# Projections of two 16-head attention stages in three F32R terms instead of fp32

**Profiler page.** One profiled execution on the slowest core, in us unless ns is written; L12 is line 12 of the kernel. 1 busy time (PEld: TensorE's weight loads), 2 busy tenths in 40 slices (PEclk: granted clock), 3 DMA queues, 4 the chain that ended last, 5 costly groups with the idle time before them and its releaser, 6 DMA issues. The chain is left out here.

```text
span 2151.3 us, 33838 instructions
## 1 busy us (share of the span) xinstructions
PE 1825.6 (85%) x11428; PEld 1152.2 (54%) x11428; DVE 1277.3 (59%) x2726; ACT 843.9 (39%) x1713; POOL 742.8 (35%) x960
## 2 busy tenths in 40 slices
PE   4899999998499999995787748988988898399997
PEld 2333333332288888884677624544544454177775
DVE  3777777775365555545777736554645455246665
ACT  1466766666322222222333313544544444212121
POOL 2232322221034334332211154443353422225556
PEclk8799999997699999997898967999989998679998
DMA  5543433440200000001111054422432240210000
GB/s 142 129 120 91 95 96 95 108 101 3 79 1 1 0 0 0 1 1 57 30 49 49 30 129 108 96 68 52 91 93 61 60 91 4 88 40 16 17 20 23
DMA packets 91369, 125.44 MB, mean 58 GB/s; under 512 B 13721, under 2 KB 45921, under 8 KB 91233
## 3 DMA queue, kind: packets, MB, share of 16 engines
q1 hardware_dynamic: 85088, 121.55, 22.7%
q0 software_dynamic: 6144, 2.12, 0.5%
HBM read 80.53 MB, written 42.99 MB: 57 GB/s over the span
## 5 line engine op out<-in xcount | busy, mean ns | idle before, releaser
L533 DVE TENSOR_REDUCE A_nm<-A_s 128x2 f32<-128x1024 f32 x256 | 309.5, 1223 | 117.7 <-PE A_s L347 117.3
L674 ACT ACTIVATE A_PT<-A_ring 128x512 f32<-128x512 f32 x512 | 278.0, 594 | 163.4 <-PE A_ring L364 160.5
L533 DVE TENSOR_REDUCE D_nm<-D_s 128x2 f32<-128x256 f32 (+3 forms) x256 | 207.1, 821 | 189.2 <-PE D_s L352 188.7
L674 ACT ACTIVATE D_PT<-D_ring 128x512 f32<-128x512 f32 (+1 forms) x384 | 181.2, 523 | 272.4 <-PE D_ring L372 270.9
L1242 DVE SCALAR_TENSOR_TENSOR all_X<-B_bank_d,B_gates,all_X 128x256 f32 (+1 forms) x160 | 77.0, 481 | 138.9 <-PE B_bank_d L82 137.0
L1386 POOL TENSOR_TENSOR B_acc_b<-B_acc_b,B_scaled 128x256 f32<-128x256 f32 x160 | 119.2, 745 | 115.9 <-ACT B_scaled L1330 108.6
L388 PE MATMUL A_av<-A_PT,A_V 128*17 128x512 f32 x1024 | 145.6, 642 | 0.2 <-ACT A_PT L674 0.2
L347 PEld LDWEIGHTS A_s<-A_KS,A_QS 48*128 48x128 f32 x512 | 50.8, 193 | 177.1 <-issue 124.8
L347 PE MATMUL D_s<-D_KS,D_QS 48*128 48x128 f32 (+3 forms) x512 | 112.2, 435 | 34.5 <-DVE D_nm L533 34.3
L347 PE MATMUL A_s<-A_KS,A_QS 48*128 48x512 f32 x512 | 134.1, 519 | 6.9 <-DVE A_nm L533 6.9
L364 PE MATMUL A_ring<-A_QS,A_KS 50*128 50x512 f32 x512 | 117.0, 447 | 24.2 <-ACT A_PT L674 18.8
(11 more groups left out here) (313 smaller groups left out, 4256.0 us busy)
## 6 DMA issues: line engine op xcount, KB each, us to landing
A_QS<-A_scratch_q SPq DMA_DIRECT2D x32, 256.0 KB, 3.5
A_KS<-A_scratch_k SPq DMA_DIRECT2D x32, 256.0 KB, 6.7
D_QS<-D_scratch_q SPq DMA_DIRECT2D x32, 256.0 KB, 3.6
D_KS<-D_scratch_k SPq DMA_DIRECT2D x32, 256.0 KB, 6.4
all_X<-in_x_dram SPq DMA_DIRECT2D x8, 512.0 KB, 7.5
A_c_t<-in_ctxT_dram SPq DMA_DIRECT2D x8, 512.0 KB, 8.3
A_scratch_q<-A_q_hi SPq DMA_DIRECT2D x16, 256.0 KB
A_scratch_q<-A_q_lo SPq DMA_DIRECT2D x16, 256.0 KB
```

What stands on the lines that cost most here:

```text
L533: dve.tensor_reduce(nm[:, G % 2, :].rearrange("p (e u) -> p e u", e=2)[:, :, u], s_ps[:, i % 2, :, 0:n], axis=AX.X, op=ALU.max, negate=Tru ...
L674: act.activation(PT[:, 2 * u + e, 0:n], ring[:, bank_of[key], 0:n], ACT.Exp, scale=DH ** -0.5).then_inc(act_took, 1)
```

**Starting point.**

| | before |
|---|---|
| median of 3 runs | 2163.96 us (2163.41 to 2178.2) |
| the profiled execution: own time, span | 2153.02 us, 2151.3 us |
| TensorE, VectorE, ScalarE, GpSimd busy | 85%, 59%, 39%, 35% of the span |
| stage A, 54 to 540 us: TensorE, VectorE, ScalarE, GpSimd busy | 448.02, 355.71, 317.21, 132.07 of 486 us |
| stage D, 1300 to 1740 us: the same | 382.27, 231.93, 201.31, 191.80 of 440 us |
| D: VectorE at L585 (`first_norm`) waits for `D_yrstd` | 45.0 us in 6 waits, longest 8.2 |
| GpSimd, copy of 128 x 512 into F32R (L717) | 0.61 us |
| TensorE, stage C, start to start of F32R matmuls with 256 columns | 0.11 to 0.13 us |
| stage D, g3 of a batch: start of the first piece of q0 (L422) | 1486.87 us |

**Computes.**

```python
# stage A: q from the normalised x, k and v from a context
qp = relu(einsum('bnd,od->bno', q, Wq)); kp = relu(einsum('bnd,od->bno', k, Wk)); vp = relu(einsum('bnd,od->bno', v, Wv))
E = NORM * einsum('bqhd,bkhd->bhqk', qh, kh)          # 16 heads of 16
out = einsum('bhqk,bkhd->bqhd', softmax(E), vh)
# stage D: q and k from rope(x), v from x
q = (q_in @ Wq.T + bq).reshape(B, S, H, D); k = (k_in @ Wk.T + bk)...; v = (v_in @ Wv.T + bv)...
attn = softmax(where(causal, einsum('bqhd,bkhd->bhqk', q, k) * scale, -inf))
x1 = layer_norm(x + einsum('bhqk,bkhd->bqhd', attn, v) @ out_proj_w.T + out_proj_b)
```

**Patch.** The weights, the normalised x and (A only) the context are split into a high and a low part in F32R. ScalarE and VectorE split the weights once per stage, and TensorE waits for them before its first transpose. GpSimd splits x and the context for every batch (a copy and a subtraction of 128 x 1024 each). The projections of q and k, and of v in A, are three products of the parts: six F32R matmuls where two fp32 ones were. v and the output projection in D stay fp32.

```diff
+        split_w = "qk" if layer1 else "qkv"
+            def three(out, lhs, rhs, piece, pieces):
+                terms = [(0, 0, c) for c in range(KC)] + [(1, 0, c) for c in range(KC)] + [(0, 1, c) for c in range(KC)]
+                size = len(terms) // pieces
+                for j in range(size * piece, size * (piece + 1)):
+                    a, r, c = terms[j]
+                    made = pe.matmul(out, lhs[a](c), rhs[r](c), start=j == 0, stop=j == len(terms) - 1, skip_group_check=True)
+                return made
...
                     if kind == "q" or layer1:
-                        taken(pe, ("xT1", b))
-                        src = x_t
+                        pe.wait_ge(x_split, b + 1)
+                        hi_of, lo_of = x_hi, x_lo
                     else:
-                        pe.wait_ge(c_in[b % 2], 16 * (b // 2 + 1))
-                        src = c_t[b % 2]
-                    made = pe.matmul(out, w[kind][:, piece, i * P:(i + 1) * P], src[:, piece, :], start=piece == 0, stop=piece == KC - 1, skip_group_check=True)
+                        pe.wait_ge(c_split, b + 1)
+                        hi_of, lo_of = c_hi, c_lo
+                    cut = slice(i * P, (i + 1) * P)
+                    made = three(out, (lambda c: w_hi[kind][:, c, cut], lambda c: w_lo[kind][:, c, cut]),
+                                 (lambda c: hi_of[:, c, :], lambda c: lo_of[:, c, :]), piece, pieces)
...
             pe.wait_ge(w_in, 16 * len(names))
+            pe.wait_ge(w_split, len(split_w))
...
+            def split_x(b):
+                taken(pool, ("xT1", b))
+                if b:
+                    ready(pool, ("k1" if layer1 else "q1", b - 1))
+                pool.tensor_copy(x_hi[:], x_t[:]).then_inc(x_hi_made, 1)
+                pool.wait_ge(x_hi_made, b + 1)
+                pool.tensor_tensor(x_lo[:], x_t[:], x_hi[:].bitcast(F32), ALU.subtract).then_inc(x_split, 1)
+
+            def split_c(b):
...
+            split_x(0)
+            if not layer1:
+                split_c(0)
             for h in range(2):
                 for n in "qk":
                     split(n, 0, h)
             rstd_of(1)
             if layer1:
                 rotate_even(1)
+            split_x(1)
+            if not layer1:
+                split_c(1)
             set_ones(1)
...
                 if G + 1 < GROUPS:
                     bounce_out(G + 1)
...
+                if g == 2 and not layer1 and b + 2 < NB:
+                    split_x(b + 2)
                 if g == 3 and b + 2 < NB:
+                    if layer1:
+                        split_x(b + 2)
                     split("q", b + 2, 0)
                 if G + 1 < GROUPS:
                     bounce_in(G + 1)
...
+                if not layer1 and g == 2 and b + 2 < NB:
+                    split_c(b + 2)
```

More of the change, by code:

```diff
@@ L102, in mha_phase @@
         w = {n: k.sb(f"w{n}", [P, KC, D]) for n in names}
+        split_w = "qk" if layer1 else "qkv"
+        w_hi = {n: k.sb(f"w{n}_hi", [P, KC, D], F32R) for n in split_w}
+        w_lo = {n: k.sb(f"w{n}_lo", [P, KC, D], F32R) for n in split_w}
         x_t = k.sb("x_t", [P, KC, S])
+        x_hi, x_lo = k.sb("x_hi", [P, KC, S], F32R), k.sb("x_lo", [P, KC, S], F32R)
         raw = {n: k.sb(f"{n}_raw", [P, S]) for n in "qk"}
@@ L133, in mha_phase @@
             c_t = [k.sb(f"c_t{i}", [P, KC, S]) for i in range(2)]
+            c_hi, c_lo = k.sb("c_hi", [P, KC, S], F32R), k.sb("c_lo", [P, KC, S], F32R)
             xn = k.sb("xn", [P, TB, D])
@@ L150, in mha_phase @@
         hi_made, lo_made = sem("hi_made"), sem("lo_made")
+        w_hi_made, w_split, x_hi_made, x_split, c_hi_made, c_split = (sem(n) for n in ("w_hi_made", "w_split", "x_hi_made", "x_split", "c_hi_made", "c_split"))
         half_out, stack_in = [sem(f"half_out{h}") for h in range(2)], [sem(f"stack_in{h}") for h in range(2)]
@@ L320, in _ @@
                     load_x(b + 2)
-                    ready(sp, ("V1", b))
+                    sp.wait_ge(c_split, b + 1)
                     load_ctx(b + 2)
@@ L416, in project @@
                     if kind == "q" or layer1:
-                        taken(pe, ("xT1", b))
-                        src = x_t
-                    else:
-                        pe.wait_ge(c_in[b % 2], 16 * (b // 2 + 1))
-                        src = c_t[b % 2]
-                    made = pe.matmul(out, w[kind][:, piece, i * P:(i + 1) * P], src[:, piece, :], start=piece == 0, stop=piece == KC - 1, skip_group_check=True)
[L423 to L428, removed]
+                        pe.wait_ge(x_split, b + 1)
+                        hi_of, lo_of = x_hi, x_lo
+                    else:
+                        pe.wait_ge(c_split, b + 1)
[3 more added lines that the diff above has]
+                                 (lambda c: hi_of[:, c, :], lambda c: lo_of[:, c, :]), piece, pieces)
+                elif layer1:
+                    src, n = (c_t[0], "v") if kind == "V" else (o_t, "o")
+                    taken(pe, ("cT1" if kind == "V" else "oT1", b))
                     t = 2 * i + piece
@@ L431, in project @@
                         made = pe.matmul(out[:, piece * D:(piece + 1) * D], src[:, c, t * P:(t + 1) * P], w[n][:, c, :], start=c == 0, stop=c == KC - 1, skip_group_check=True)
+                else:
+                    pe.wait_ge(c_split, b + 1)
+                    cut = slice((2 * i + piece) * P, (2 * i + piece + 1) * P)
+                    made = three(out[:, piece * D:(piece + 1) * D], (lambda c: c_hi[:, c, cut], lambda c: c_lo[:, c, cut]),
+                                 (lambda c: w_hi["v"][:, c, :], lambda c: w_lo["v"][:, c, :]), 0, 1)
                 if piece == pieces - 1:
@@ L586, in first_norm, with weight_low @@
                 made.then_inc(y_normed, 1)
+            def weight_low():
+                for i, n in enumerate(split_w):
+                    dve.wait_ge(w_hi_made, i + 1)
+                    dve.tensor_tensor(w_lo[n][:], w[n][:], w_hi[n][:].bitcast(F32), ALU.subtract).then_inc(w_split, 1)
             def set_ones():
@@ L599, in _ @@
                 rotate_odd(0)
+            weight_low()
             if layer1:
@@ L657, in take @@
                 else:
+                    if kind == "xT" and i == 0 and b:
+                        act.wait_ge(x_split, b)
                     dst = {"xT": x_t, "cT": c_t[0], "oT": o_t if layer1 else None}[kind]
@@ L680, in copy_ot @@
                 act.activation(OT[:], av[:], ACT.Copy).then_inc(ot_copied, 1)
+            for i, n in enumerate(split_w):
+                act.wait_ge(w_in, 16 * len(names))
+                act.activation(w_hi[n][:], w[n][:], ACT.Copy).then_inc(w_hi_made, 1)
             if layer1:
@@ L719, in split @@
                 pool.tensor_tensor(lo[n][:], raw[n][:], hi[n][:].bitcast(F32), ALU.subtract).then_inc(lo_made, 1)
+            def split_x(b):
[6 more added lines that the diff above has]
+            def split_c(b):
+                pool.wait_ge(c_in[b % 2], 16 * (b // 2 + 1))
+                if b:
+                    ready(pool, ("V1", b - 1))
+                pool.tensor_copy(c_hi[:], c_t[b % 2][:]).then_inc(c_hi_made, 1)
+                pool.wait_ge(c_hi_made, b + 1)
+                pool.tensor_tensor(c_lo[:], c_t[b % 2][:], c_hi[:].bitcast(F32), ALU.subtract).then_inc(c_split, 1)
             def add_output(G):
```

**Outcome.** Run time went up by 2.3%.

The changed kernel takes 2215.4 us (2210.66 to 2217.57, 4 runs) where the kernel before takes 2163.68: ratio 1.0226, interval 1.0172 to 1.0279. It is slower, by some 52 us or 1.7 to 2.8%. The profiled execution took 2217.57 us, its span 2215.5.

What follows compares the result with a forecast made beforehand. The prediction took TensorE to bound stage A and most of D. Projections saved 23 us, waits in D added 23, prologues 12 in A and 7 in D: +19 us, so 2183 us, range 2158 to 2208.

Steps and rivals of the forecast that it cites:

- TensorE's wait for GpSimd's split of x in stage D: Stage D, g3: q0 needs GpSimd's split and starts 3.9 us later, TensorE standing still; six batches, 23 us.
- D's steady part: Stage D's batches after its prologue: 23 us of waits against 7 us counted as saved by the projections, +16 us.
- A's steady part: Stage A after its prologue: 48 projections save 16 us; GpSimd has room for the splits, which add 0 us.
- the prologues: Starts of stages A and D: splits ahead of the first projections add 12 us in A and 7 in D.
- the rival: Stage D: wait for yrstd covers much of GpSimd's splits, projections at the lower clock save twice as much; 2148 us.
- the delay runs on through yrstd: Stage D, g3: VectorE already waits 8.19 us for the chain behind q0, so the 3.9 us isn't made up.
- the saving of 23 us: Projections in A and D: 0.34 us less each for 512 columns, 16 us in A and 7 counted in D.

**Why the prediction was wrong.**

The measured 2215.4 us lie above the forecast range of 2158 to 2208; the forecast was 2183. The direction was right (+19 forecast, +52 measured). The step that failed is the price of TensorE's wait for GpSimd's split of x in stage D: the place of the wait was named, but it was counted at its own length of 3.9 us a batch, and the low clock behind it was left out. By term, D's steady part was forecast at +16 us and came to +44, A's steady part at -16 and came to some -4, the prologues at +19 and came to some +11.

- **That GpSimd's split of x in stage D holds TensorE ahead of the projection q0: right.** Forecast was a wait of 3.9 us in six batches; the trace of the changed kernel has waits of 3.8. With the split and the transposes ahead of it moved one group earlier, all other work kept, the kernel took 2179.6 us instead of 2215.4. With the wait kept and the products back in fp32 it took 2216.6. So the wait makes most of the loss, the products don't.
- **That this wait costs its own length, 23 us: wrong, and the largest of the misses.** With the change undone in D alone the kernel took 2165.3 us, so D costs 50 us, 6 of them in its prologue. In the traces TensorE's idle time in D grew by 19 to 20 us, about what was forecast; the rest is busy time. The sum left out what TensorE does behind a wait: its clock is granted at 0.50, 1.2 GHz, where it had been 1.00, and what follows takes longer. With VectorE's wait for yrstd taken out of both kernels, the steps from q0 on took 5.15 us without the change; with it, 3.91 us of idle and 7.62 us of work. The trace of the kernel before had the sign: behind VectorE's wait of 8.2 us, in which TensorE idled 5.5 us, the clock stood at 0.50 from 1495 to 1503 us. Every term of the sum was taken from durations at full clock; the low clock entered only the rival, as a gain.
- **That the delay runs on through yrstd, GpSimd's input to VectorE's layer norm, and isn't made up: half right.** VectorE's wait grew from 8.2 to 13.9 us. But that chain isn't what makes the change dear: with yrstd made ahead of the bounce and the split, the changed kernel took 2167.5 us and the kernel before 2107.6, still 60 us apart.
- **That six F32R matmuls save 0.34 us against two fp32 ones, 23 us in all: the rate right, most of the saving not there.** The F32R matmuls start 0.23 us apart, as forecast. But of 16 us forecast for stage A some 4 came: from the first scores to the last it took 473.5 us before, 469.6 in the trace of the kernel with A alone changed (475.8 in that of the whole change). Single traces vary by more than that: a second one with A unchanged shows 481.2 us, and the six with A changed 469.3 to 475.8. The runs bound it: with only A changed the kernel took 4 us less to 8 us more than before (the 95% interval), and its prologue 6 us more in its trace, so A's scores gain 10 us at most. Its groups show where: the two groups of a batch with two projections of q and k, from one transpose of the maxima to the next at full clock, went from 15.0 to 14.75 us, 0.27 us of the 0.68 counted; the group with the projections of v has no clear gain (15.3 to 16.6 us before, 15.2 to 16.4 after). What takes the rest wasn't isolated; the listed waits for ScalarE's exponentials are equal, 14 us in 308. With A's prologue 5 to 6 us longer, the kernel with only A changed took 2165.3 us against 2163.6. In D, F32R or fp32 products with the same waits gave 2215.4 and 2216.6 us, which can't tell a saving of 7 us from none; with both waits taken away, a batch at the same clock was at most 0.6 us shorter where the count has 0.9 (7 us over eight batches). The two errors, the saving of 23 us counted in full and the wait at 23 us, lay in the same direction.
- **Prologues, 12 us for A and 7 for D: D right, A too large.** Measured were 5.2 and 5.9 us. In A the first projection came 5.3 us late (16.92 to 22.21 us), but batch 1's first transpose only 1.5 (41.96 to 43.49). Most of what was made up is VectorE's norm of batch 1: it started 4.7 us late but took 1.38 us instead of 4.53, since GpSimd's fill of the keys (a memset of 3.5 us), which ran beside it before, now stands behind the splits. From that transpose on, the split of x adds 3.5, and that of the context, running beside the projection of q0, 0.5. The sum counted both splits of both batches in full or nearly.
- **The strongest way to the other side, GpSimd's splits absorbed in D and 2148 us: it didn't come.** The wait for yrstd covered none of it, since q0 stands ahead of yrstd in the chain: VectorE's wait grew by 5.7 us.

The main cause, in one line: GpSimd splits x in g3 right ahead of q0, TensorE stands 3.8 us a batch for it and then runs at half clock; moving the split and the transposes earlier, with all products and splits kept, brings back 36 of D's 50 us, and 41 of 60 where the second wait has been taken away too. Some 11 us in D stay unexplained, and whether the products or GpSimd's added work bring them wasn't tested.

**What to carry to other kernels.**

A wait of TensorE in a dense stretch costs its length and the low clock behind it: look in the windows at what clock the kernel already has behind waits of that length, and price a new one by that, here 6.4 us for 3.9 (6.8 by whole batches). A saving counted matmul by matmul on the busiest engine need not arrive: in A 0.27 us of 0.68 a group did, in D none that shows, so it shouldn't be set in full against a cost. And when work is moved to an idle engine, its place in that engine's order counts more than its length: put it behind what others wait for.

**What the runs showed of the hardware.**

- The mean clock in batches with identical instructions and equal waits of VectorE ranged from 0.81 to 0.93 within one execution, and the batches from 71.4 to 81.6 us.
- Two small GpSimd instructions (0.25 and 1.04 us) put a few places earlier took 56 us from the kernel before, more than the five waits of 8.2 us that they ended. A batch took 71 to 75 us at a clock of 0.89 to 0.93, and then 62.6 to 64.7 us at 0.97 to 1.00.
- VectorE's norm of four tiles took 4.47 us beside GpSimd's copy and subtraction, and 1.37 us without them. By the Trainium skill, SBUF — State Buffer, "SBUF: two separate sides", the two engines share a pair of ports: GpSimd and VectorE, the latter in some of its operations, can't use it together, and whichever starts first holds it for its whole instruction. The trace agrees, the norm ended after the subtraction had (1512.87 against 1512.08 us). Another norm of that size, beside GpSimd's memset of 3.51 us, took 4.53 us, and 1.38 in the changed kernel, where the memset comes later.
